# The end of an attention layer: projection on four row tiles, the image added by identity products

### What does this kernel compute?

```python
attn1 = softmax(einsum('bnid,bnjd->bnij', q1, k1))       # heads over rows
out3 = einsum('bnij,bnjd->bnid', attn1, v1) + q1
attn2 = softmax(einsum('bnid,bnjd->bnij', q2, k2))       # heads over columns
out4 = einsum('bnij,bnjd->bnid', attn2, v2) + q2
out3, out4 = _merge_h(out3, h, w), _merge_w(out4, h, w)
return _proj(out3, proj_w, proj_b) + _proj(out4, proj_w, proj_b) + residual
# _proj: einsum('bchw,oc->bohw', x, w) + b; residual is the layer's input x
```

### What was edited?

The image is put into PSUM first, by a product of the identity with a patch of `x0` for each chunk. The projection is cut into products of 32 contracted rows, the nonzero ones, which land on four row tiles and two column tiles of TensorE; a round takes four chunks, each on another row tile, and each chunk comes up in two rounds for the columns and two for the rows. The columns start when half of them are turned. VectorE does its 16 transposes without adds between. ScalarE then takes six chunks out of PSUM with the bias, and VectorE two.

```diff
@@ -729,6 +729,10 @@
         eng.wait_ge(unit, 4 * HEADS)
         eng.wait_ge(attn_out, 2 * HEADS - 1 + t)
 
+    def wait_sums(eng, t):
+
+        eng.wait_ge(averaged, 2 * HEADS - 1 + t)
+
...
@@ -780,57 +790,91 @@
         strip, right = divmod(g, 2)
         return STRIP * strip, HALF_W * right, strip // 2, right
 
-    def on_tensor(pe, wait_attention):
-        def project(g):
-            top, left, low, right = corner(g)
+    def patch(image, g):
+        top, left, _, _ = corner(g)
+        return image[:].rearrange("p (h w) -> p h w", w=W)[:, top:top + STRIP, left:left + HALF_W]
+
+    def inside(g):
+        top, left, _, _ = corner(g)
+        return pad[:, R + top:R + top + STRIP, R + left:R + left + HALF_W]
+
+    def on_tensor(pe, wait_attention, wait_sums):
+        def tile(cp, k, g, moving, stop):
+
+            part = slice(64 * cp + 32 * k, 64 * cp + 32 * k + 32)
+            for q in range(2):
+                mm = pe.matmul(ps[64 * q:64 * q + 64, g, :], outblk[part, k, :], moving(part, q),
+                               start=False, stop=stop)
+            return mm
+
+        def column_tile(cp, g):
+            top, left, low, _ = corner(g)
             first = top - HALF_H * low
-            for q in range(2):
-                pe.matmul(ps[64 * q:64 * q + 64, g, :], outblk[:, low, :],
-                          turned_c[:, q, left:left + HALF_W, first:first + STRIP].rearrange("p w h -> p h w"),
-                          start=True, stop=False)
-            for q in range(2):
-                mm = pe.matmul(ps[64 * q:64 * q + 64, g, :], outblk[:, right, :],
-                               turned_r[:, q, top:top + STRIP, :], start=False, stop=True)
-            mm.then_inc(projected, 1)
-
+            return tile(cp, low, g, lambda part, q: turned_c[part, q, left:left + HALF_W, first:first + STRIP]
+                 .rearrange("p w h -> p h w"), False)
+
+        def row_tile(cp, g):
+            top, _, _, right = corner(g)
+            return tile(cp, right, g, lambda part, q: turned_r[part, q, top:top + STRIP, :], cp != cp_first(g))
+
+        def cp_first(g):
+
+            return g // 2 % 2
+
+        pe.wait_ge(x_again, 16)
+        for g in range(CHUNKS):
+            if g == 4:
+                wait_sums(pe, 0)
+            if g == 6:
+                wait_sums(pe, 1)
+            pe.matmul(ps[:, g, :], ident[:], patch(x0, g), start=True, stop=False)
         pe.wait_ge(outblk_in, 16)
-        pe.wait_ge(cols_turned, 2 * 4)
-        for g in range(CHUNKS):
-            if g % 2 == 0:
-                pe.wait_ge(rows_turned, 2 * (g // 2) + 2)
-            project(g)
-
-    def on_scalar(act, wait_attention):
+        for right in range(2):
+            pe.wait_ge(cols_turned, 4 * right + 4)
+            for turn in range(2):
+                if right or turn:
+                    pe.wait_ge(four_tiles, 2 * right + turn)
+                for strip in range(4):
+                    g = 2 * strip + right
+                    mm = column_tile(cp_first(g) ^ turn, g)
+                mm.then_inc(four_tiles, 1)
+        for pair in range(2):
+            pe.wait_ge(rows_turned, 4 * pair + 4)
+            for turn in range(2):
+                if turn or pair == 0:
+                    pe.wait_ge(four_tiles, 4 + pair + turn)
+                for g in range(4 * pair, 4 * pair + 4):
+                    mm = row_tile(cp_first(g) ^ turn, g)
+                    if turn == 1:
+                        mm.then_inc(projected, 1)
+                    elif g == 4 * pair + 3:
+                        mm.then_inc(four_tiles, 1)
+
+    def on_scalar(act, wait_attention, wait_sums):
         wait_attention(act, 0)
-
-    def on_vector(dve, wait_attention):
+        act.wait_ge(bias2_ready, 1)
+        for g in (0, 1, 2, 3, 4, 6):
+            act.wait_ge(projected, g + 1)
+            act.activation(inside(g), ps[:, g, :].rearrange("p (h w) -> p h w", w=HALF_W), ACT.Identity,
+                           bias=bias2[:, 0:1], scale=1.0).then_inc(biased_s, 1)
+
+    def on_vector(dve, wait_attention, wait_sums):
         pb = vec[:, VEC["proj_b"]:VEC["proj_b"] + 1]
         dve.tensor_tensor(bias2[:], pb, pb, ALU.add).then_inc(bias2_ready, 1)
-        dve.wait_ge(bias2_ready, 1)
         wait_attention(dve, 1)
         for j in range(4):
             for q in range(2):
                 part = slice(STRIP * j, STRIP * j + STRIP)
                 dve.transpose(turned_c[:, q, part], columns[:, q, part]).then_inc(cols_turned, 1)
-
-        def add(g):
-            top, left, low, right = corner(g)
-            dve.wait_ge(projected, g + 1)
-            dve.scalar_tensor_tensor(
-                out=pad[:, R + top:R + top + STRIP, R + left:R + left + HALF_W],
-                in0=ps[:, g, :].rearrange("p (h w) -> p h w", w=HALF_W), scalar=bias2[:, 0:1],
-                in1=x0[:].rearrange("p (h w) -> p h w", w=W)[:, top:top + STRIP, left:left + HALF_W],
-                op0=ALU.add, op1=ALU.add).then_inc(added, 1)
-        dve.wait_ge(x_again, 16)
         for j in range(4):
             for q in range(2):
                 part = slice(STRIP * j, STRIP * j + STRIP)
                 dve.transpose(turned_r[:, q, part], rows[:, q, part]).then_inc(rows_turned, 1)
-            if j > 0:
-                add(2 * j - 2)
-                add(2 * j - 1)
-        add(CHUNKS - 2)
-        add(CHUNKS - 1)
+        dve.wait_ge(bias2_ready, 1)
+        for g in (5, 7):
+            dve.wait_ge(projected, g + 1)
+            dve.tensor_scalar(inside(g), ps[:, g, :].rearrange("p (h w) -> p h w", w=HALF_W), bias2[:, 0:1], None,
+                              ALU.add).then_inc(biased_v, 1)
 
     return on_tensor, on_scalar, on_vector
```

More of the change, by code:

```diff
@@ L115, in build @@
             with ExitStack() as hd:
-                after = l0_out(sem, lambda n, s: sb(hd, n, s), vec, ps, x0, x_again, attn_c, attn_r,
+                after = l0_out(sem, lambda n, s: sb(hd, n, s), vec, ps, ident, x0, x_again, attn_c, attn_r,
                                later["outblk"], pad_a,
@@ L739, in _ @@
             heads_of(pe, pe_head)
-            out_tensor(pe, wait_attention)
+            out_tensor(pe, wait_attention, wait_sums)
         @block.scalar
@@ L745, in _ @@
             heads_of(act, act_head)
-            out_scalar(act, wait_attention)
+            out_scalar(act, wait_attention, wait_sums)
         @block.vector
@@ L752, in _ @@
             heads_of(dve, dve_head)
-            out_vector(dve, wait_attention)
+            out_vector(dve, wait_attention, wait_sums)
         @block.gpsimd
@@ L761, in _, with l0_out @@
             heads_of(pool, pool_head)
-def l0_out(sem, sb, vec, ps, x0, x_again, attn_c, attn_r, out_weights, pad, turned):
+def l0_out(sem, sb, vec, ps, ident, x0, x_again, attn_c, attn_r, out_weights, pad, turned):
     bias2 = sb("bias2", [P, 1])
@@ L769, in l0_out @@
     projected = sem("o_projected")
-    added = sem("o_added")
+    four_tiles = sem("o_four_tiles")
+    biased_s = sem("o_biased_s")
+    biased_v = sem("o_biased_v")
     bias2_ready = sem("o_bias2")
```

### What does the profiler show before the change?

One profiled execution on the slowest core, in us unless ns is written; L12 is line 12 of the kernel. 1 busy time (PEld: TensorE's weight loads), 2 busy tenths in 40 slices (PEclk: granted clock), 3 DMA queues, 4 the chain that ended last, 5 costly groups with the idle time before them and its releaser, 6 DMA issues. The chain is left out here.

```text
span 481.4 us, 15796 instructions
## 1 busy us (share of the span) xinstructions
PE 394.4 (82%) x7056; PEld 245.6 (51%) x7056; DVE 281.4 (58%) x465; ACT 239.5 (50%) x304; POOL 108.0 (22%) x134
## 2 busy tenths in 40 slices
PE   4658997877799990989889999939998889999970
PEld 1258862322498880224555555528774555555540
DVE  1697477684388889536664343463954663444443
ACT  1657376676233320004448888840202447888862
POOL 3140002232000000017406432110006503324211
PEclk9959999998599995899999999978999999999995
DMA  8960000000000000000000000000000000000004
GB/s 185 171 234 1 1 3 0 1 0 0 1 3 3 0 3 1 0 1 1 1 3 4 4 5 4 5 1 1 0 1 1 1 1 4 4 4 4 5 3 175
DMA packets 8239, 10.13 MB, mean 21 GB/s; under 512 B 5535, under 2 KB 6896, under 8 KB 8048
## 3 DMA queue, kind: packets, MB, share of 16 engines
q1 hardware_dynamic: 7152, 8.82, 6.7%
q10 hardware_dynamic: 1024, 0.36, 0.4%
HBM read 7.06 MB, written 2.11 MB: 19 GB/s over the span
## 5 line engine op out<-in xcount | busy, mean ns | idle before, releaser
L1030 ACT ACTIVATE g_wgt<-ps 128x1024 f32<-128x1024 f32 x128 | 124.1, 1021 | 38.8 <-PE ps L1021 38.8
L1044 PEld LDWEIGHTS ps<-g_wgt,g_xt 128*17 128x17 f32 x4096 | 58.7, 97 | 48.9 <-ACT g_wgt L1030 43.1
L1021 PE MATMUL ps<-g_diag,g_exponents 32*128 32x512 f32 x512 | 73.0, 638 | 9.1 <-ACT g_wgt L1030 5.6
L1044 PE MATMUL ps<-g_wgt,g_xt 128*17 128x64 f32 x4096 | 69.7, 220 | 3.8 <-DVE g_xt L1007 1.9
L1054 DVE STREAM_TRANSPOSE g_swung<-ps 128x512 f32<-128x512 f32 x32 | 22.9, 717 | 80.6 <-PE ps L1044 80.6
L930 ACT ACTIVATE g_hid<-ps,vec 128x512 f32<-128x512 f32 x16 | 11.0, 687 | 68.9 <-PE ps L917 68.9
L1086 POOL TENSOR_TENSOR g_diag<-g_scl,hot 128x512 f32<-128x512 f32 x32 | 33.2, 1056 | 30.8 <-PE ps L1021 25.4
L1302 PE MATMUL ps<-high,wb 128*128 128x512 f32 x72 | 30.5, 423 | 8.2 <-DVE rest L1331 8.2
L470 PE MATMUL ps<-conv_img,projblk 128*32 128x512 f32 x256 | 35.7, 693 | 0.0
L527 ACT ACTIVATE biased<-ps,beta_o 128x512 f32<-128x512 f32 x32 | 25.9, 840 | 14.4 <-PE ps L470 14.4
L1021 PEld LDWEIGHTS ps<-g_diag,g_exponents 32*128 32x128 f32 x512 | 20.8, 183 | 19.2 <-ACT g_wgt L1030 8.1
(11 more groups left out here) (161 smaller groups left out, 645.6 us busy)
## 6 DMA issues: line engine op xcount, KB each, us to landing
x<-in_x SPq DMA_DIRECT2D x8, 256.0 KB, 6.8
x<-in_x SPq DMA_DIRECT2D x1, 2048.0 KB, 8.8
out<-pad_a SPq DMA_DIRECT2D x4, 512.0 KB, 3.9
windows<-band SPq DMA_DIRECT2D x4, 256.0 KB, 4.9
c_weight<-in_c_weight SPq DMA_DIRECT2D x1, 576.0 KB, 4.2
g_gband<-in_g_gband SPq DMA_DIRECT2D x2, 128.0 KB, 2.9
g_w<-in_g_w SPq DMA_DIRECT2D x2, 128.0 KB, 2.7
onehot<-in_onehot ACTq DMA_DIRECT2D x1, 128.0 KB
```

Of the source, the lines that this page charges most:

```text
L1021: mm = pe.matmul(ps[:, pair(2 * f + g // 2) + g % 2, :], gband[part, t, :], diag[r % 2][h][part].rearrange("p a n -> p (a n)"), start=True ...
L1030: act.activation(wgt[r % 2][h][:, t, parity].rearrange("p u a n -> p (u a n)"), ps[:, pair(n):pair(n) + 2, :].rearrange("p u n -> p (u n)" ...
L1044: mm = pe.matmul(ps[32 * j:32 * j + MX, O_BANK[h], 64 * cb:64 * cb + 64], xt[r + t][:, cb, 2 * j + h, :], wgt[r % 2][h][:, t, parity, :, 4 ...
```

### How fast was the old version?

| what | value |
|---|---|
| time, median of 3 runs | 485.14 us (481.12 to 486.95) |
| the profiled execution's own time | 483.36 us |
| its span | 481.4 us |
| TensorE matmul busy | 394.4 us (82%) |
| VectorE busy | 281.4 us (58%) |
| ScalarE busy | 239.5 us (50%) |
| GpSimd busy | 108.0 us (22%) |
| mean granted TensorE clock | 0.938 |
| L788, column products, 32 instructions | 15.9 us busy, mean 1063 ns |
| L792, row products, 32 instructions | 9.5 us busy, mean 655 ns |
| L819, bias and image, 8 instructions | 6.0 us busy, mean 750 ns |

### What happened to the run time?

Change in run time: -2.5%.

The changed kernel takes 471.65 us, the median of 4 runs (469.96 to 474.7), against 484.46 us of the kernel before in the same comparison: a ratio of 0.975, 95% interval 0.971 to 0.980. The profiled execution took 471.36 us, with a span of 469.4 us.

What follows compares the result with a forecast made beforehand. TensorE was taken to bound the stretch from 191.48 us. Identity products to 186.6, column rounds to 194.6, row rounds to 199.6 and sums to 201.5 end 13 us before 214.44: predicted 472.2 us, range 467 to 480.

Steps and rivals of the forecast that it cites:

- Four row tiles run together: First layer's projection: 32-row tiles overlap, so four chunks' halves take 1.71 + 0.3 us a column round, 0.88 + 0.3 a row round.
- The prediction's rival: Projection: 32-row tiles don't run together across row groups; stretch ends near 230, kernel about 500 us; slower by over 2%: 0.06.
- The sum: First layer's end: column rounds to 194.6, row rounds to 199.6, ScalarE's sums to 201.5, 13 us before 214.44.
- The idle time is used by identity products: TensorE's 11.94 us idle before the projection: eight identity products at about 0.88 us fill it, from 179.5 to 186.6.
- The clock in the column rounds: Projection's column rounds: identity products should keep the clock up; if it stays low, about half of the gain goes.

### Why was the prediction right, and where its steps were not?

**The main cause.** The end of the first layer was bound by TensorE, and TensorE's projection got shorter and began sooner. The stretch from VectorE's first column transpose to the second layer's first product shrank from 32.90 to 19.86 us, by 13.04. From the start of the projection to that product it took 23.43 us before (191.48 to 214.91) and 15.31 us after (186.47 to 201.78), 8.12 us less. The start moved from 9.47 to 4.55 us behind VectorE's first transpose, 4.92 us sooner. Together that is the 13.04 us. The first term is the row tiles': with the projection put back on 128 contracted rows, and the identity products, the early start and ScalarE's copying out of the sums kept, the kernel took 479.5 us (ratio 0.994 to the kernel before, 0.992 to 0.996), and its stretch was 8.21 us longer than that of the changed kernel. Of the second term, 3.15 us are the start on half of the column transposes: with the wait for all of them put back the columns started at 7.70 us. The other 1.77 us are there because the columns no longer wait for the first row transposes too.

**Four row tiles run together: right.** It was taken from eight 32-row instructions of the second layer in 1.14 us. Here a round, 16 instructions of 32 x 512 on eight tiles, takes 1.12 to 1.24 us where it reads adjacent elements, while four instructions on two full-height tiles took 0.88 us. The Trainium skill, "TensorE: Matmul & The Clock Gate", Part 3, has row and column tiles packed together in its table of measured speedups; the trace agrees that they run at once. The prediction's rival, that the tiles might not overlap and the kernel take 500 us, is refuted by the same rows.

**The sum: right, with two terms off that cancel.** Columns were forecast done at 194.6 with rounds of 2.0 us; they were done at 195.28, 2.20 us each. ScalarE's sums were forecast at 0.75 us each; six followed each other at 0.60 us, 3.58 us in all. The last sum was forecast for about 201.5 and came at 201.31. The time of 472.2 us was 13 us off 485.14; measured were 471.65 against 484.46. That these agree to less than 1 us is in part luck, as the changed kernel's own executions span 469.96 to 474.7 us and a loss told below was not in the sum.

**The idle time is used by identity products: right.** Forecast from 179.5 to 186.6, measured from 179.41, with the first column round at 186.47. What it is worth is smaller than its size suggests. With image and bias added on VectorE again, the stretch grew by only 1.34 us (TensorE idle until the columns) and 1.81 us (identity products run for nothing); in both kernels VectorE's 16 transposes and eight adds, one behind the other, set the end. Starting the columns on half of their transposes is worth 3.46 us: with that wait alone put back, the stretch was 23.32 instead of 19.86 us.

**The clock in the column rounds: wrong.** The prediction said that about half of the gain would go if the clock stayed low through them. With the columns put off until all are turned, TensorE idled for 3.09 us ahead of them, the clock was 0.50, and the first two column rounds took 4.69 us, against 4.32 and 4.49 us at 1.00. No run kept it low through all four rounds; an estimate from these rows, twice 4.69 - 4.32, is 0.7 us of 13. The column products read one element in every 128 bytes of a partition, and it is this reading that sets their time: made contiguous, a round took 1.24 us. The trace before the change had it already: column products took 1.80 us at 0.50 and 1.71 us at 1.00, row products 1.68 and 0.88 us. These are its windows, in the order column, row, column, row (length, busy per engine, granted clock, DMA share, GB/s):

```profile
191.48:193.28 1.80, 1.80 (x4) 0.53 (x6) 1.80 (x2) 0.00 (x0) 0.00 (x0) 0.50 0.03 9
193.28:194.96 1.68, 1.68 (x7) 0.51 (x4) 0.00 (x0) 0.00 (x0) 0.00 (x0) 0.50 0.00 0
197.69:199.40 1.71, 1.71 (x6) 0.37 (x4) 1.47 (x2) 0.00 (x0) 0.00 (x0) 1.00 0.00 0
199.40:200.28 0.88, 0.88 (x7) 0.37 (x5) 0.88 (x2) 0.00 (x0) 0.00 (x0) 1.00 0.00 0
```

"Advanced Engine Details and Errata" of the Trainium skill, SBUF Cachelines, names a penalty for reads that go to another cache line with each access; the trace agrees, with 2.1 to 2.3 us against 1.24.

**A loss that the prediction did not have.** At the start of the second layer the clock fell to 0.50 in the changed kernel, and the work up to the layer's first group of exponent products took 20.2 us instead of 18.8. So 1.4 of the 13.0 us are given back at once. With three more products that shorten TensorE's wait there from 2.02 to 0.53 us the clock stayed at 1.00 and that work took 18.8 us. With VectorE's adds and the identity products run for nothing the wait was 3.57 us, and that work took 21.4 us. Whole times vary too much between runs to show the 1.4 us.

### What carries over to other kernels?

When block-structured weights leave half or more of the contracted rows at zero, cut the product into 32-row tiles that take different chunks at once, after checking in the trace what one product costs and that no other engine is near the same length. Here 8 us came from it, and the next engine, VectorE's transposes, was nearly reached: with the columns read as adjacent elements (1.24 instead of 2.20 us a round) the stretch was only 0.23 us shorter, in the one execution of that kernel. To measure a part of such a change, compare a stretch between two fixed events; whole times hid the 3.46 us of the early start here.

### What did the hardware show that was not expected?

- Matmuls whose moving operand takes one float32 in every 128 bytes went nearly independent of the granted clock: 1.80 us at 0.50 and 1.71 us at 1.00, where contiguous ones took 1.68 and 0.88 us. Warming TensorE for such products brought little.
- The clock's fall at the start of the second layer doesn't follow from the length of the wait alone. It stayed at 1.00 after waits of 0.53 us (three more products behind the projection) and 1.26 us (before the change, and with 128 contracted rows), and was 0.50 within 2 us of the next product after 3.30 and 3.57 us (adds on VectorE). After the same 2.02 us it fell in the changed kernel and where the columns waited for all their transposes, but not where they read adjacent elements, in the one execution of that kernel. Where it stayed, the work up to the first exponent products took 18.8 us in all four kernels. What else decides was not tried.
- Back to back, ScalarE's six chunks out of PSUM followed each other at 0.60 us and VectorE's eight adds at 0.67 us, less than one of them lasts alone (0.69 us in ScalarE's case with gaps between, 0.75 us for an add of the kernel before).
